# Four small moves in the attention stage of a graph network: store pieces, register loads, spare products and one-hots

### Which function is being tuned?

```python
edge_index = jnp.stack([src, dst])
h = jnp.maximum(_layernorm(x, axis=-1), 0.0)
x = x + _L0_gnn_ref(h, edge_index, ...)
...
# in _L0_gnn_ref, for each of the two attentions (4 heads of 64, 8 of 32):
e = jax.nn.leaky_relu(alpha_s[src] + alpha_d[dst], negative_slope=0.2)
m = jax.ops.segment_max(e, dst, num_segments=n_nodes)
ex = jnp.exp(e - m[dst])
denom = jax.ops.segment_sum(ex, dst, num_segments=n_nodes)
a = ex / (denom[dst] + 1e-16)
msg = h[src] * a[:, :, None]
out = jax.ops.segment_sum(msg, dst, num_segments=n_nodes)
```

### What was edited?

SyncE stores pieces 2 and 3 of round i-2 in the first two groups of its round i, and pieces 0 and 1 of round i-1 in the last two. VectorE's work on a group is split in two functions, `start` and `end`, and its loop now goes from `end` to the next `start`; it loads one tile number a group in `end`, after the first `weigh` of `start`, and one more a round. TensorE loads one tile number a group. The products into `idle` are gone. The one-hots by source modulo 128 (`lo_hot`) with v = 3, 4 and 5 are made by ScalarE, as Abs and Relu, one group ahead; TensorE waits for them before the counting products.

```diff
+LOW = 3
 PIECE = (0, 7, 13, 19, 25)
...
-                            if not (isinstance(i, int) and i < 2):
-                                store(i - 2, PIECE[k], PIECE[k + 1], i * 64 + (k * 16 - 112))
+                            if not (isinstance(g, int) and g < 6):
+                                piece = (k + 2) % 4
+                                store(i - 2 + k // 2, PIECE[piece], PIECE[piece + 1], i * 64 + (k * 16 - 80))
...
+                        def low_hots(g, q):
+                            if not is_first(g):
+                                act.wait_ge(low_ready, g)
+                            for v in range(LOW, CS):
+                                m = nc.scalar.activation(beside[:, v - LOW, :], iota_row[:], ACT.Abs, bias=column(lo_step, g * CS + v), scale=-1.0)
+                            m.then_inc(beside_ready, 1)
+                            act.wait_ge(beside_ready, g + 1)
+                            if not (isinstance(g, int) and g < 2):
+                                act.wait_ge(counted, g - 1)
+                            nc.scalar.activation(lo_hot[q][:, LOW:, :], beside[:], ACT.Relu, bias=1.0, scale=-1.0).then_inc(low_ready, 1)
...
                             if within(j, 1):
+                                low_hots(j + 1, (k + 1) % 2)
                                 rescale(j + 1, (k + 1) % 2)
                             evacuate(j, j + 1, i if k == 0 else None)
...
-                        def work(j, k, tiles):
+                        def work(j, k):
                             q = k % 2
-                            keep_clock(2)
...
                             if within(j, 1):
+                                (tile,) = read_registers(nc, group_table, j + 1, 1, ET.PE, NT - 1)
                                 node_tops(j + 1, (k + 1) % 4)
                             pe.wait_ge(hots_ready, j + 1)
+                            pe.wait_ge(low_ready, j + 1)
                             for v in range(CS):
                                 m = count(q, v, at_word(word, v))
                             m.then_inc(counted, 1)
-                            keep_clock(2)
                             add_up(j, k, 0)
                             if within(j, 2):
                                 turn(j + 2)
-                            keep_clock(2)
                             add_up(j, k, 1)
-                            keep_clock(2)
                             add_up(j, k, 2)
                             if within(j, 1):
-                                look_up(j + 1, tiles[k])
+                                look_up(j + 1, tile)
                             add_up(j, k, U - 1)
...
-                        def body(i, last):
-                            tiles = read_registers(nc, group_table, i * 4 + 1, 3 if last else 4, ET.PE, NT - 1)
...
                             for v in range(first, last):
-                                TS(lo_hot[q][:, v, :], iota_bf[:], column(lo_step, g * CS + v), None, ALU.is_equal)
+                                if v < LOW:
+                                    TS(lo_hot[q][:, v, :], iota_bf[:], column(lo_step, g * CS + v), None, ALU.is_equal)
...
-                        def work(j, k, i, tile_before, tile_after, places):
-                            o.enter(j)
+                        def start(j, k, i, tile_before):
...
                             dve.wait_ge(weight_ready, j + 1)
                             weigh(j, k, 0)
...
+                        def end(j, k, i, places):
+                            o.enter(j)
+                            q = k % 2
+                            (tile_after,) = read_registers(nc, group_table, j + 1, 1, ET.DVE, NT - 1)
                             n = o.did(no_edge(j + 1))
...
+                        def round_of(i, groups, places):
+                            (tile,) = read_registers(nc, group_table, i * 4, 1, ET.DVE, NT - 1)
+                            for k in range(groups):
+                                after = end(i * 4 + k, k, i, places)
+                                start(i * 4 + k + 1, (k + 1) % 4, i + (k + 1) // 4, tile)
+                                tile = after
+                            return tile
...
                             with dve.Fori(first, last) as i:
-                                tiles = read_registers(nc, group_table, i * 4 - 1, 6, ET.DVE, NT - 1)
-                                for k in range(4):
-                                    work(i * 4 + k, k, i, tiles[k], tiles[k + 2], places)
+                                round_of(i, 4, places)
```

More of the change, by code:

```diff
@@ L943, in program @@
                 away = sb("away", [P, U, P], F32, inner)
+                beside = sb("beside", [P, CS - LOW, P], F32, inner)
                 apart = sb("apart", [P, U, P], F32, inner)
@@ L962, in program @@
                 counts = ps("counts", [P, CS * AT], F32, inner)
-                idle = ps("idle", [P, 240], F32, inner)
                 p_step = ps("p_step", [P, 512], F32, inner)
@@ L973, in program @@
                  scale_ready, hotT_ready, tab_ready, arg_ready, weight_ready, msg_ready, summed, scaled, added,
-                 hots_ready, counted, evacuated, empty_ready, x_out, stored, apart_ready, g_order) = (sem("a_" + x) for x in (
+                 hots_ready, beside_ready, low_ready, counted, evacuated, empty_ready, x_out, stored, apart_ready, g_order) = (sem("a_" + x) for x in (
                      "idx_ready", "scores_ready", "turned_in", "run_ready", "run_turned", "rhs_ready", "hot_ready", "away_ready", "tops",
                      "fall_ready", "hi_ready", "scale_ready", "hotT_ready", "tab_ready", "arg_ready", "weight_ready", "msg_ready",
-                     "summed", "scaled", "added", "hots_ready", "counted", "evacuated", "empty_ready", "x_out", "stored", "apart_ready", "order"))
+                     "summed", "scaled", "added", "hots_ready", "beside_ready", "low_ready", "counted", "evacuated", "empty_ready", "x_out", "stored", "apart_ready", "order"))
                 def heads(ap):
@@ L1024, in _ @@
                             sp.dma_start(brow[:, w], a[name].partition_broadcast(P)).then_inc(c_in, 16)
-                        for r in range(ROUNDS - 2, ROUNDS):
-                            store(r, 0, NT, (ROUNDS - 2) * 64 + (r - ROUNDS + 2) * 16 + 16)
-                        sp.wait_ge(stored, (ROUNDS - 2) * 64 + 48)
+                        store(ROUNDS - 2, PIECE[2], NT, ROUNDS * 64 - 80)
+                        store(ROUNDS - 1, 0, NT, ROUNDS * 64 - 64)
+                        sp.wait_ge(stored, ROUNDS * 64 - 48)
                         sp.dma_start(x_sb[:], x_dram).then_inc(x_back, 16)
@@ L1108, in _ @@
                         take_scores(1, 1, 0)
+                        low_hots(0, 0)
                         rescale(0, 0)
@@ L1230, in at_word @@
                                                       skip_runtime_bounds_check_because="the word holds at most v places at step v when it is made")
-                        def keep_clock(n):
-                            for i in range(n):
-                                nc.tensor.matmul(idle[:], ident16[:], nothing[:, 0:240], start=True, stop=True, skip_group_check=True)
-                        def body(i, last):
-                            tiles = read_registers(nc, group_table, i * 4 + 1, 3 if last else 4, ET.PE, NT - 1)
-                            for k in range(4):
-                                work(i * 4 + k, k, tiles)
                         pe.wait_ge(empty_ready, 1)
@@ L1247, in _ @@
                         turn(1)
[L1248 to L1251, removed]
+                        for k in range(4):
+                            work(k, k)
+                        with pe.Fori(1, ROUNDS - 1) as i:
+                            for k in range(4):
+                                work(i * 4 + k, k)
+                        for k in range(4):
+                            work(GROUPS - 4 + k, k)
                     @block.vector
@@ L1394, in work @@
                                 run_up(j + 2, q, (i + (k + 2) // 4) * 2 + (k + 2) % 4 // 2)
-                            assert o.n == PER - (not places)
+                            return tile_after
+                        def round_of(i, groups, places):
[5 more added lines that the diff above has]
+                            return tile
                         tile = read_registers(nc, group_table, 0, 1, ET.DVE, NT - 1)[0]
@@ L1409, in _ @@
                         run_up(1, 1, 0)
+                        start(0, 0, 0, None)
                         o.begin(PER)
-                        tiles = (None, *read_registers(nc, group_table, 0, 5, ET.DVE, NT - 1))
-                        for k in range(4):
-                            work(k, k, 0, tiles[k], tiles[k + 2], True)
+                        round_of(0, 4, True)
                         for first, last, places in ((1, NT, True), (NT, ROUNDS - 1, False)):
@@ L1419, in _ @@
```

(7 more changed lines are left out.)

### What did one profiled run look like?

The page is one execution under the profiler, slowest core; times in us unless marked ns, Lnnn a source line. Parts: engine busy times, 40 slices in busy tenths (PEclk is TensorE's granted clock), DMA queues, the critical chain, the costliest instruction groups (busy, mean ns, idle before and its releaser), DMA issues. The chain is left out here.

```text
span 3795.2 us, 71724 instructions
## 1 busy us (share of the span) xinstructions
PE 3242.8 (85%) x17613; PEld 2212.5 (58%) x17614; DVE 2263.6 (60%) x7537; ACT 1505.7 (40%) x3233; POOL 1477.4 (39%) x1510
## 2 busy tenths in 40 slices
PE   2767899888999898867999999999697888988978
PEld 1445666666666666654555555555353666666644
DVE  7576788777888777784222223232343566666668
ACT  3143445444444444424131313130264555555522
POOL 4143344333444333200736363632000266666700
PEclk9878899888988888887999999999799999999989
DMA  3368666666666667723536353534278244444420
GB/s 89 75 222 282 155 170 178 162 160 161 172 171 171 164 161 169 143 64 103 191 113 190 119 189 117 186 123 137 62 196 207 91 124 124 127 122 125 120 51 21
DMA packets 494376, 541.28 MB, mean 143 GB/s; under 512 B 132349, under 2 KB 410571, under 8 KB 493929
## 3 DMA queue, kind: packets, MB, share of 16 engines
q1 hardware_dynamic: 400441, 284.80, 26.8%
q0 software_dynamic: 82592, 237.73, 23.2%
q10 hardware_dynamic: 11280, 18.02, 1.3%
HBM read 414.48 MB, written 105.43 MB: 137 GB/s over the span
## 5 line engine op out<-in xcount | busy, mean ns | idle before, releaser
L1115 POOL DMA_INDIRECT rows<-att_dram,idx x512 | 548.3, 1071 | 824.2 <-PE p_out L1177 703.7
L1177 PE MATMUL p_out<-rows,hot 128*128 128x266 f32 x2048 | 613.9, 426 | 0.4 <-DVE rows L1322 0.4
L1679 PE MATMUL p_hi<-cbuf,parts 128*128 128x400 f16 x1750 | 581.9, 332 | 0.0
L1678 PE MATMUL p_lo<-cbuf,parts 128*128 128x400 f16 x1750 | 581.8, 332 | 0.0
L1749 POOL DMA_INDIRECT rec_dram<-records,edge_place x416 | 411.1, 988 | 407.1 <-PE p_hi L1782 199.5
L2261 POOL DMA_INDIRECT col_rows<-col_dram,m_idx x440 | 417.6, 949 | 250.5 <-issue 134.6
L1177 PEld LDWEIGHTS p_out<-rows,hot 128*128 128x128 f32 x2048 | 386.8, 210 | 51.4 <-DVE rows L1322 0.7
L1322 DVE TENSOR_TENSOR rows<-rows 128x512 f32<-128x512 f32 x512 | 349.8, 684 | 69.4 <-ACT rows L1083 69.3
L1706 DVE TENSOR_TENSOR node_sum<-p_hi,low_sb 128x400 f32<-128x400 f32 x80 | 45.9, 574 | 544.0 <-ACT low_sb L1697 544.0
L1077 ACT CAST x_sb<-counts 128x1500 f32 x128 | 181.0, 1414 | 222.1 <-DMA count_dram<-x_sb 165.9
L1697 ACT ACTIVATE low_sb<-p_lo 128x400 f32<-128x400 f32 x80 | 39.8, 504 | 567.9 <-PE p_hi L1679 563.3
(11 more groups left out here) (462 smaller groups left out, 6254.6 us busy)
## 6 DMA issues: line engine op xcount, KB each, us to landing
cbuf<-count_dram SPq DMA_DIRECT2D x40, 2500.0 KB
count_dram<-x_sb SPq DMA_DIRECT2D x90, 384.0 KB
dl_rep<-dl_dram SPq DMA_DIRECT2D x128, 256.0 KB
g_rows<-count_dram SPq DMA_DIRECT2D x25, 800.0 KB, 4.7
rec_dram<-blank ACTq DMA_DIRECT2D x1, 17600.0 KB, 75.9
m_group_rows<-rec_dram SPq DMA_DIRECT2D x110, 160.0 KB
records<-in_edges POOLq DMA_DIRECT2D x32, 520.0 KB
count_dram<-x_sb SPq DMA_DIRECT2D x30, 448.0 KB
```

Of the source, the lines that this page charges most:

```text
L1115: nc.gpsimd.indirect_dma_start(rows[r][:, u, :], None, att_dram, bass.IndirectOffsetOnAxis(ap=idx[r][:, u:u + 1].bitcast(U32), axis=0)).th ...
L1177: m = nc.tensor.matmul(p_out[:, side, 0:HALF], hot[k][:, u, :], rows[k][:, u, side * HALF:(side + 1) * HALF], start=(u == 0), stop=(u == U ...
L1678: nc.tensor.matmul(p_lo[m][:], parts[:, k, m, 1, :], cbuf[q][:, k, :], start=(k == 0), stop=(k == NT - 1))
L1679: r = nc.tensor.matmul(p_hi[m][:], parts[:, k, m, 0, :], cbuf[q][:, k, :], start=(k == 0), stop=(k == NT - 1))
```

### What were the times without the change?

| what | value |
|---|---|
| median of 3 runs | 3780.75 us (3776.7 to 3807.83) |
| profiled execution | 3796.9 us, span 3795.2 us |
| 400 to 1400 us: groups evacuated (line 1077) | 93 |
| 400 to 1400 us: ScalarE waits for VectorE's value to rescale by (line 1064) | 212.6 us in 93 waits |
| 400 to 1400 us: ScalarE, line 1047, one Abs of 128x128 | 386 ns |
| 800 to 1000 us: busy TensorE, VectorE, ScalarE | 175.91, 158.58, 95.51 us |
| 800 to 1000 us: granted TensorE clock, DMA share | 0.88, 0.62 |

### Did it help?

Run time went down by 6.3%.

The change takes 3560.65 us (3548.98 to 3568.18, ten runs) against 3803.13 us for the kernel before in the ten runs beside it: a ratio of 0.9367, with a 95% interval of 0.934 to 0.9395. The profiled execution spans 3554.4 us against 3795.2 us, 240.8 us less. The stage's last counting product starts at 1374.0 us instead of 1611.1 us, 237.1 us earlier, so nearly all of the gain lies in this stage.

What follows compares the result with a forecast made beforehand. It blamed two stalls a round in the attention stage, each followed by a lower TensorE clock: 250 us plus 38 for one-hots, less 30 and 48, sums to 210 us, giving 3,570 us, range 3,490 to 3,680.

Steps and rivals of the forecast that it cites:

- The stalls of a round: Attention stage: two stalls make a round 43.4 us instead of 34.8; removing 8.6 us in some 29 rounds gives 250 us.
- the store wait: ScalarE's evacuation waits 5.6 us a round for stores of the round two back; issuing the last piece earlier should remove it.
- the register loads: VectorE stands 2 us a round before the first sum over looked-up scores; the change should remove this stall.
- waiting for nothing but its own register loads: Claimed cause of VectorE's 46.5 us idle, 2 us a round, before the first sum over the looked-up scores.
- Three one-hots off VectorE: Attention groups: one-hots of 253 ns each leave VectorE, counted as 0.3 us a group, 38 us, since part filled waits.
- The spare products: TensorE, 742 products of 285 ns: not the bound in a quiet group, where VectorE is as full; counted as nothing.
- loads and branch that stay visible: Attention rounds: 1 us a round still lost to register loads and the loop's branch, 30 us against the gain.
- drops of the clock: TensorE's clock drops once in every second round, at 3 us each, 48 us against the gain.
- The strongest way to the other side: TensorE without spare products waits every group, mostly at lower clock: 11.5 us a group instead of 10.85, 3,865 us.

Runs made afterwards that it cites:

- run 263: The whole change with all six one-hots by source modulo 128 put back on VectorE: 3823.37 us, ratio 1.0044 to the kernel before.

### Why was the prediction right in the total and wrong in its parts?

The time, 3560.65 us, lies 9 us from the predicted 3,570. The main cause is that the evacuation of the counts no longer waits for the stores of the round two back. With the store pieces moved forward and nothing else changed, the kernel took 3600.6 us against 3803.5 us beside it, 203 of the 242 us; with the whole change and only the store pieces put back it took 3789.0 us, ScalarE stood 7.5 us a round before the evacuation and TensorE 6.4 us before the next clear.

- **The stalls of a round, counted as 8.6 us in 29 rounds, 250 us.** The sum was near, the split was not. (The round that it counted by took 43.8 us and not 43.4, since the rows begin with the second of its three clears.) The prediction took the store wait and the register loads for which VectorE stands at the head of a round for two causes of like rank. Moving the store pieces alone cut VectorE's stand at the loads from 2 us to 1.04 us a round, and with the loads alone put back to the head of the round the kernel took 3569.5 us, 9 us more than the change and not told apart from it: in 8 of 20 rounds TensorE's clock fell behind the loads and the round took 36.0 to 36.5 us, but the other 12 took 34.7 to 34.9, less than the 35.0 to 35.5 of the change. The step that failed reads "waiting for nothing but its own register loads": the profile had said only that no releaser was seen, and half of these 2 us went once the stores no longer held the round up. By what way is not shown; while VectorE stood there the DMA engines moved 247 to 308 GB/s in the kernel before, and 194 to 250 with the store pieces moved.
- **Three one-hots off VectorE, counted as 0.3 us a group, 38 us.** Right: with them put back on VectorE, and 40 empty instructions ahead of its loop that keep it from a stall told of below, the kernel took 3594.3 us, 34 us more. A quiet group, one without a long wait, fell from 8.69 to 8.44 us.
- **The spare products, counted as nothing.** Nearly right: with them put back the kernel took 3574.3 us, 14 us more.
- **Taken off: 30 us for loads and branch that stay visible, 48 us for drops of the clock.** The first was right: VectorE stands 0.95 us a round at the head of its loop. The second was wrong: the granted clock is 1.00 from 400 to 1200 us, and the three products with which TensorE clears the counting banks take 0.82 us in every group of the round read. TensorE's clock fell behind long waits, such as the 7.59 us with the store pieces put back, after which one group took 11.32 us where the next took 8.40, and such waits are gone.
- **The strongest way to the other side, a lower clock without the spare products.** It did not come: the clock is 1.00 with and without them. TensorE's waits in a quiet group, some 0.3 us for an operand from VectorE, did not bring it down.

That the time came out within 9 us is partly luck. Against the ten runs of the kernel before, 3803 us, the gain is 242 us, 32 more than the 210 us that were summed; the predicted time is still near, since it was taken from a first median of 3781 us, 22 us too low. The three smaller parts, 9, 14 and 34 us, and the 203 us of the store pieces add to some 260 us, 17 more than was measured together; the first two are hardly clear of the noise.

What the prediction did not see at all is that moving the loads made VectorE's loop longer, 279 instructions instead of 270 with all six one-hots, and shifted it in the program. With the one-hots left on VectorE and the other three parts made, the kernel took 3823.4 us, no gain at all, for VectorE stood 8.1 us a round while its instruction queue moved data. Forty empty instructions ahead of that loop brought the time to 3594.3 us. The one-hots moved to ScalarE shortened the loop to 255 instructions, and in the change it stands 0.95 us a round; so this part, worth 34 us by its work, also kept the loop clear of that stall. Whether the shorter loop or its place did that, no run tells apart.

### What carries over to other kernels?

Look at which transfer a buffer's next use waits for, and issue its last piece so early that it lands before; a wait of 5.6 us a round on an engine that seemed half idle cost 203 us here, nearly 7 us in each of the 30 rounds that had such a store to wait for, with the wait of the engine behind it and the lower clock after it. An idle time for which the profile shows no releaser has no known cause yet: look at the instruction queue and at the place in the loop before calling it a register load. And before a part is judged by taking it out, see whether the program's length and place have changed with it: a run 263 us slower said nothing about the work of twelve one-hots a round.

### What did the runs show of the hardware that was not expected?

A VectorE loop of 279 instructions stood 8.1 us in each pass at its jump back, with 153 packets on the instruction queue, and the same loop 40 instructions later stood 0.93 us, with 38 packets. The kernel before, with 270 instructions, and the second loop of the slow kernel, with 273, did not stall so. With less work around it a wait can grow: with the stores at their old place ScalarE waited 5.6 us a round for them in the kernel before, and 7.5 us with the other three parts of the change, so that these brought almost nothing (3789 us against 3806 beside it). And TensorE's clock fell behind a short stand too: with the register loads at the head of the round and nothing else put back, the granted clock was 0.79 in a stretch of 8 us behind it in 8 rounds of 20, and 1.00 in the same stretch of the others, though TensorE waited some 0.7 us for VectorE there in all of them. What tells the eight from the rest, no run shows.
